# Last batch of an attention with a second probability buffer, an output projection in three portions, and the next stage's scale made earlier

**Trace summary.** The page is one execution under the profiler, slowest core; times in us unless marked ns, Lnnn a source line. Parts: engine busy times, 40 slices in busy tenths (PEclk is TensorE's granted clock), DMA queues, the critical chain, the costliest instruction groups (busy, mean ns, idle before and its releaser), DMA issues. The chain is left out here.

```text
span 1517.3 us, 28850 instructions
## 1 busy us (share of the span) xinstructions
PE 1364.2 (90%) x11489; PEld 924.3 (61%) x11489; DVE 1173.8 (77%) x1923; ACT 1021.1 (67%) x1592; POOL 73.7 (5%) x238
## 2 busy tenths in 40 slices
PE   2596999999999999999999999999999999549777
PEld 2464677667766776677667766776667666435343
DVE  7746788778878887788878887888787777537878
ACT  2637876788678767786787678767776666526770
POOL 0000000100010001000100010000000000000015
PEclk9698999999999999999999999999999999778999
DMA  7015567756675676567665676567664776544222
GB/s 275 8 53 98 94 116 142 140 107 117 140 139 107 117 149 130 113 110 157 129 118 109 148 139 117 109 140 133 125 114 81 136 156 116 102 113 158 50 72 73
DMA packets 493856, 180.13 MB, mean 119 GB/s; under 512 B 468988, under 2 KB 471852, under 8 KB 492700
## 3 DMA queue, kind: packets, MB, share of 16 engines
q1 hardware_dynamic: 493724, 178.29, 57.5%
HBM read 46.92 MB, written 13.89 MB: 40 GB/s over the span
## 5 line engine op out<-in xcount | busy, mean ns | idle before, releaser
L782 ACT ACTIVATE p_parts<-probs,linv 112x974 f16<-112x974 f32 x256 | 278.5, 1106 | 132.1 <-DMA p_t<-p_parts 115.7
L915 DVE SCALAR_TENSOR_TENSOR p_parts<-probs,linv,p_parts 112x974 f16<-112x974 f32 x256 | 305.7, 1229 | 31.5 <-ACT p_parts L782 31.1
L774 ACT ACTIVATE probs<-sc,nbias,scales 112x974 f32<-112x974 f32 x256 | 295.4, 1161 | 42.2 <-DVE p_parts L915 37.7
L904 DVE TENSOR_REDUCE mx<-sc 112x2 f32<-112x1948 f32 x128 | 279.6, 2185 | 54.5 <-PE sc L711 51.1
L641 PE MATMUL pj<-wkv_hi,xt_hi 128*128 128x256 f16 x1024 | 280.8, 274 | 0.0
L642 PE MATMUL pj<-wkv_lo,xt_hi 128*128 128x256 f16 x1024 | 280.3, 274 | 0.0
L643 PE MATMUL pj<-wkv_hi,xt_lo 128*128 128x256 f16 x1024 | 280.2, 274 | 0.0
L641 PE MATMUL pj<-xt_hi,wkv_hi 128*128 128x487 f16 x512 | 190.8, 373 | 0.8 <-DVE xt_lo L880 0.4
L642 PE MATMUL pj<-xt_lo,wkv_hi 128*128 128x487 f16 x512 | 190.3, 372 | 0.0
L643 PE MATMUL pj<-xt_hi,wkv_lo 128*128 128x487 f16 x512 | 189.4, 370 | 0.0
L726 PE MATMUL ob<-p_t,v_hi 128*64 128x224 f16 x2048 | 161.4, 262 | 6.3 <-DVE o_lo L920 6.3
(11 more groups left out here) (175 smaller groups left out, 2179.2 us busy)
## 6 DMA issues: line engine op xcount, KB each, us to landing
rows<-in_ctx SPq DMA_DIRECT2D x8, 1280.0 KB
kv_raw<-in_L_xcond_Wkv SPq DMA_DIRECT2D x4, 1024.0 KB, 8.9
p_t<-p_parts SPq DMA_TRANSPOSE x256, 4.6
rows<-in_x SPq DMA_DIRECT2D x8, 448.0 KB
x_res<-in_x SPq DMA_DIRECT2D x8, 448.0 KB, 3.9
x_scratch<-x_res SPq DMA_DIRECT2D x8, 448.0 KB, 4.2
xn_scratch<-x_res SPq DMA_DIRECT2D x8, 448.0 KB, 4.1
rows<-xn_scratch SPq DMA_DIRECT2D x8, 448.0 KB, 7.4
```

The lines of the kernel that those rows point to most:

```text
L774: nc.scalar.activation(probs[0:QT, a, :].rearrange("q (n k) -> q n k", n=2), sc[0:QT, a, :, 0:KH], ACT.Exp, bias=nbias[0:QT, a:a + 1], sca ...
L782: nc.scalar.activation(p_parts[0:QT, a, 0, 0:KEYS], probs[0:QT, a, :], ACT.Copy, scale=linv[0:QT, a:a + 1]).then_inc(p_hi_done, 1)
L904: nc.vector.tensor_reduce(mx[0:QT], sc[0:QT, :, :, 0:KH], AX.XY, ALU.max).then_inc(mx_ready, 1)
L915: nc.vector.scalar_tensor_tensor(p_parts[0:QT, a, 1, 0:KEYS], probs[0:QT, a, :], linv[0:QT, a:a + 1], p_parts[0:QT, a, 0, 0:KEYS], ALU.mul ...
```

**Old kernel.**

| | before |
|---|---|
| median of 3 runs | 1516.38 us |
| profiled execution, its own time | 1519.05 us |
| its span in the profile | 1517.3 us |
| mean granted TensorE clock | 0.966 |
| TensorE busy, 300 to 700 us | 391.08 of 400 us, clock 1.00 |
| TensorE busy, 1300 to 1320 us | 10.26 of 20 us, clock 0.67 |
| TensorE busy, 1320 to 1340 us | 12.07 of 20 us, clock 0.69 |
| TensorE busy, 1340 to 1360 us | 8.07 of 20 us, clock 0.82 |
| transpose of probabilities, issue to landing | 4.6 us (median of 256) |

**Task.**

```python
B, SQ, CTX, D, HEADS, DH = 8, 224, 750, 512, 16, 64
# attention of the normalised x on (normalised context, itself), 8 batches
q  = lat @ Wq.T                       # lat: [8, 224, 512] -> [8, 224, 1024]
kv = concat(ctx, lat) @ Wkv.T         # 974 keys
w  = softmax(q @ k.T / sqrt(64))
x  = x + (w @ v) @ Wo.T
# feed-forward with fake quantisation: ONE scale for all of its input
xn = layernorm(x)
a_scale = sigmoid(clip_x) * max(abs(xn)) / 127      # maximum over all 8 batches
xq = clip(round(xn / a_scale), -128, 127) * a_scale
h  = fake_quant(silu(xq @ Wg_q.T) * (xq @ Wu_q.T))  # w_gate, w_up: 1408 x 512
x  = x + h @ Wd_q.T
```

**Change tried.** Three things, all at the end of the attention. (1) From step 112 on, odd steps use a second buffer for `probs` and `p_parts`, laid over the half of `xt_hi` and `xt_lo` that the last batch leaves free; the exponentials and the high half wait for the step before last. The transposing DMA gets a wait for the transpose of the same head one step before. (2) The output projection of the last batch goes in portions: pairs 0 to 4 before the weighting of pair 6, pair 5 behind it, pair 6 before the weighting of pair 7, pair 7 at its old place; before it was pairs 0 to 6 before the weighting of pair 7. (3) For the last batch the largest absolute value of the normalised rows is worked out from each row's maximum and minimum, mean and deviation; it is shared over the partitions and made into `a_scale` and `a_inv` in the attention's block, and the feed-forward's own sharing of it goes. The store of the last normalised rows waits for the normalising alone.

```diff
+        spare_parts = xt_hi[:, B % 2].rearrange("p (a h) k -> p a h k", a=2)
+        spare_probs = xt_lo[:, B % 2].rearrange("p (a h) k -> p a (h k)", a=2).bitcast(F32)[:, :, 0:KEYS]
...
+        def spare(ts):
+            return ts >= LAST_BATCH and ts % 2 == 1
+        def buffer_before(ts):
+            if ts < LAST_BATCH + 2:
+                return None if spare(ts) or ts == 0 else ts - 1
+            return ts - 2
...
                 def turn_probs(ts, a):
                     sp.wait_ge(p_lo_done, 2 * ts + a + 1)
+                    if ts >= LAST_BATCH:
+                        sp.wait_ge(p_turned[a], 16 * ts)
...
                         if u[0] == "P":
-                            if u == ("P", B - 1, PAIRS - 1):
+                            for p, c0, c1 in ((PAIRS - 2, 0, PAIRS - 3), (PAIRS - 1, PAIRS - 2, PAIRS - 1)):
+                                if u == ("P", B - 1, p):
+                                    for j in range(2):
+                                        project(("W", B - 1, j), c0, c1)
+                            weigh(*u[1:])
+                            if u == ("P", B - 1, PAIRS - 2):
                                 for j in range(2):
-                                    project(("W", B - 1, j), 0, PAIRS - 1)
-                            weigh(*u[1:])
+                                    project(("W", B - 1, j), PAIRS - 3, PAIRS - 2)
...
+                pe.wait_ge(top_spread, 1)
+                nc.tensor.matmul(ob[:, 0:P], t["ones"][:], t["spread"][:], start=True, stop=True).then_inc(tops_shared, 1)
...
                 def exponent(ts, a):
                     act.wait_ge(bias_ready, ts + 1)
-                    if ts:
-                        act.wait_ge(p_lo_done, 2 * ts + a - 1)
+                    before = buffer_before(ts)
+                    if before is not None:
+                        act.wait_ge(p_lo_done, 2 * before + a + 1)
...
                 def high_part(ts, a):
                     act.wait_ge(linv_ready, ts + 1)
-                    if ts:
-                        act.wait_ge(p_turned[a], 16 * ts)
+                    before = buffer_before(ts)
+                    if before is not None:
+                        act.wait_ge(p_turned[a], 16 * (before + 1))
...
+                def last_top():
+                    q = slice(0, QT)
+                    nc.vector.tensor_reduce(y_far[q, 0, :], x_res[q], AX.X, ALU.max)
+                    nc.vector.tensor_reduce(y_far[q, 1, :], x_res[q], AX.X, ALU.min).then_inc(far_ready, 1)
+                    dve.wait_ge(far_ready, 1)
+                    nc.vector.tensor_tensor(y_far[q, 0, :], y_far[q, 0, :], y_neg_mean[q], ALU.add)
+                    c.link(nc.vector.tensor_tensor(y_far[q, 1, :], y_far[q, 1, :], y_neg_mean[q], ALU.add))
+                    c.link(nc.vector.scalar_tensor_tensor(y_far[q, 0, :], y_far[q, 1, :], -1.0, y_far[q, 0, :], ALU.mult, ALU.max))
+                    dve.wait_ge(y_rstd_ready, B)
+                    c.link(nc.vector.tensor_tensor(y_far[q, 0, :], y_far[q, 0, :], y_rstd[q], ALU.mult))
+                    c.link(nc.vector.tensor_reduce(y_top[q], y_far[q, 0, :], AX.X, ALU.max))
+                    dve.wait_ge(x_topped, B)
+                    c.link(nc.vector.tensor_tensor(t["x_top"][q], t["x_top"][q], y_top[q], ALU.max))
+                    nc.vector.tensor_scalar(t["spread"][:], ident[:], t["x_top"][:], None, ALU.mult).then_inc(top_spread, 1)
+                    scale, inv = t["a_scale"][:, 0:1], t["a_inv"][:, 0:1]
+                    dve.wait_ge(tops_shared, 1)
+                    c.link(nc.vector.tensor_reduce(scale, ob[:, 0:P], AX.X, ALU.max))
+                    c.link(nc.vector.tensor_tensor(scale, scale, t["sig"][:, 0:1], ALU.mult))
+                    c.link(nc.vector.tensor_scalar(scale, scale, 1.0 / QMAX, TINY, ALU.mult, ALU.max))
+                    nc.vector.reciprocal(inv, scale)
...
-                act_scale(0, t["x_top"][:])
```

More of the change, by code:

```diff
@@ L93, in build @@
         t = {name: ctx.enter_context(nc.sbuf_tensor(name, shape, F32)) for name, shape in (
-            ("ident", [P, P]), ("magic", [P, 1]), ("w_scale", [P, 2 * NI + C]), ("x_top", [P, 1]), ("sig", [P, 2]),
+            ("ident", [P, P]), ("magic", [P, 1]), ("w_scale", [P, 2 * NI + C]), ("x_top", [P, 1]), ("sig", [P, 2]), ("ones", [P, P]), ("spread", [P, P]), ("a_scale", [P, 2]), ("a_inv", [P, 2]),
             ("x_res", [P, 2, D]))}
@@ L440 @@
 FIRST_STEP, LAST_STEP = -16, 16 * B + 8
+LAST_BATCH = 16 * (B - 1)
 SPLIT_BY_ACT = "KQVX"
@@ L485, in attention @@
             sb("y_" + n, [P, 2], F32) for n in ("var", "bits", "seed", "neg_half", "neg_mean", "square", "rstd", "nmr"))
-        y_top = sb("y_top", [P, 1], F32)
+        y_top, y_far = sb("y_top", [P, 1], F32), sb("y_far", [P, 2, 2], F32)
         w_raw = x_res[:, 0, :]
@@ L506, in attention @@
         y_seeded, y_rstd_ready, y_normed = sem("y_seeded"), sem("y_rstd_ready"), sem("y_normed")
-        y_top_ready, x_topped = sem("y_top_ready"), sem("x_topped")
+        y_top_ready, x_topped, top_spread, tops_shared, far_ready = sem("y_top_ready"), sem("x_topped"), sem("top_spread"), sem("tops_shared"), sem("far_ready")
         use_of, hi_of = {}, {}
@@ L515, in attention, with parts_of, probs_of @@
                         hi_of[u] = len(hi_of)
+        def spare(ts):
[4 more added lines that the diff above has]
+            return ts - 2
+        def parts_of(ts):
+            return spare_parts if spare(ts) else p_parts
+        def probs_of(ts):
+            return spare_probs if spare(ts) else probs
         def bank_of(u):
@@ L544, in turn_probs @@
                     sp.dma_start_transpose(p_t[:, slot, a, :, j * QT:(j + 1) * QT],
-                                           p_parts[0:QT, a, :, :].rearrange("q a k -> q (a k)")).then_inc(p_turned[a], 16)
+                                           parts_of(ts)[0:QT, a, :, :].rearrange("q a k -> q (a k)")).then_inc(p_turned[a], 16)
                 def load_next_rows(b):
@@ L559, in store_normed @@
                 def store_normed(b):
-                    sp.wait_ge(x_topped, b + 2)
+                    if b < B - 1:
+                        sp.wait_ge(x_topped, b + 2)
+                    else:
+                        sp.wait_ge(y_normed, 2 * B)
                     sp.dma_start(xn_dram[b].rearrange("(j p) d -> p j d", p=QT), x_res[0:QT]).then_inc(xn_stored, 16)
@@ L615, in _ @@
             def _(pool):
+                nc.gpsimd.memset(t["ones"][:], 1.0)
                 nc.gpsimd.tensor_copy(identb[:], ident[:]).then_inc(consts, 1)
@@ L771, in exponent @@
                     act.wait_ge(bias_ready, ts + 1)
-                    if ts:
-                        act.wait_ge(p_lo_done, 2 * ts + a - 1)
-                    nc.scalar.activation(probs[0:QT, a, :].rearrange("q (n k) -> q n k", n=2), sc[0:QT, a, :, 0:KH], ACT.Exp,
+                    before = buffer_before(ts)
+                    if before is not None:
+                        act.wait_ge(p_lo_done, 2 * before + a + 1)
+                    nc.scalar.activation(probs_of(ts)[0:QT, a, :].rearrange("q (n k) -> q n k", n=2), sc[0:QT, a, :, 0:KH], ACT.Exp,
                                          bias=nbias[0:QT, a:a + 1], scale=scales[0:QT, SIGMA:SIGMA + 1],
@@ L779, in high_part @@
                     act.wait_ge(linv_ready, ts + 1)
-                    if ts:
-                        act.wait_ge(p_turned[a], 16 * ts)
-                    nc.scalar.activation(p_parts[0:QT, a, 0, 0:KEYS], probs[0:QT, a, :], ACT.Copy,
+                    before = buffer_before(ts)
+                    if before is not None:
+                        act.wait_ge(p_turned[a], 16 * (before + 1))
+                    nc.scalar.activation(parts_of(ts)[0:QT, a, 0, 0:KEYS], probs_of(ts)[0:QT, a, :], ACT.Copy,
                                          scale=linv[0:QT, a:a + 1]).then_inc(p_hi_done, 1)
@@ L791, in normalise_result @@
                     act.wait_ge(y_rstd_ready, b + 1)
+                    if b == B - 1:
+                        act.wait_ge(far_ready, 1)
                     for j in range(2):
@@ L914, in low_part @@
                     dve.wait_ge(p_hi_done, 2 * ts + a + 1)
-                    nc.vector.scalar_tensor_tensor(p_parts[0:QT, a, 1, 0:KEYS], probs[0:QT, a, :], linv[0:QT, a:a + 1],
-                                                   p_parts[0:QT, a, 0, 0:KEYS], ALU.mult, ALU.subtract).then_inc(p_lo_done, 1)
+                    nc.vector.scalar_tensor_tensor(parts_of(ts)[0:QT, a, 1, 0:KEYS], probs_of(ts)[0:QT, a, :], linv[0:QT, a:a + 1],
+                                                   parts_of(ts)[0:QT, a, 0, 0:KEYS], ALU.mult, ALU.subtract).then_inc(p_lo_done, 1)
                 def weighed(b, p):
@@ L935, in others @@
                             result_deviation(u[1])
+                            if u[1] == B - 1:
+                                last_top()
                         elif u[0] == "H":
-                            result_top(u[1])
```

(29 more changed lines are left out.)

**After the run.** Run time went down by 1.3%.

The changed kernel takes 1496.09 us (median of 4 runs, 1495.56 to 1499.27) against 1516.59 us before (4 runs); the ratio is 0.9874, with a 95% interval of 0.986 to 0.9889. That is 19.1 us less by the ratio and 20.5 by the medians, where 15.6 were forecast; the time lies in the forecast range. The profiled execution after took 1496.37 us, with a span of 1494.6 us.

A forecast was written before the change was run, and what follows sets the result against it. TensorE was taken to bound the kernel up to the last batch, then a loop through ScalarE's exponentials. Buffers 6 to 7, output projection 6 to 7 and scale 2.4 us sum to 15 to 16 us less: 1500.8 us, range 1495 to 1507.

The forecast's parts named there:

- short waits buy nothing while TensorE is busy: Up to the last batch: TensorE is busy nearly all the time, so shorter waits elsewhere gain nothing there.
- The loop of the last steps: Last batch's end: two buffers remove waits of 1.31 us per step and 1.78 us before last rounding; 6 to 7 us.
- nearly lost to a value projection: One of about five last steps at 1.0 to 1.3 us gains little, as ScalarE awaits a value projection in order.
- The output projection: Last batch: 30 of 42 matmuls before pair 6's weighting, 12 before the last, end the last weighting 6 to 7 us earlier.
- less if the clock stays low: Caveat on the output projection's 6 to 7 us: the gain shrinks if TensorE's clock stays low in that stretch.
- The scale: Normalising to feed-forward's first rounding: extremes run during GpSimd's deviation, small steps overlap normalising; about 2.4 us less.
- The way to the slow side: New DMA-queue wait serialises a step's transposes; 16 steps take 10.3, not 8.9 us each: 1529 us; slower by over 0.2%: 0.02.

The follow-up runs named there:

- the two other kernels with the old code there: Kernel before with only the output projection's portions: 1508.91 us; kernel before with only the normalised rows' group loads moved behind the last step: 1512.39 us.

**Why the direction and the range held, and which terms were wrong.**

The forecast was 1500.8 us (1495 to 1507) and the measured time 1496.1: right in direction and inside the range, by a sum of three terms of which two were mis-sized in opposite ways. Along the path of the traces the buffers gave 15.6 us where 6 to 7 were forecast, the output projection in portions gave 2.2 beside them where 6 to 7 were forecast, and the scale 3.1 where 2.4 were. That the total came out near is partly luck.

**Main cause.** The second buffer for the probabilities is what makes the kernel faster. With both buffers alone it took 1502.3 us against 1517.6 before (ratio 0.9894, by which it is 16 us), most of the 19 to 20 us of the whole change. Both halves of the buffer are needed: with only the f16 halves doubled the kernel gained 10.5 us, with only the exponentials doubled 2.3, with both doubled 16. ScalarE works in its order of instructions, so removing one of its two waits in a step moves part of the time to the other: with only the exponentials doubled, the wait for the low half was gone, and the two waits for the transposing DMA in the last full step were 3.8 us instead of 2.8.

**The forecast that short waits buy nothing while TensorE is busy.** This step failed. The forecast counted a gain in about five last steps alone and 0 us in the steps before them, where TensorE has projections to do; the measured gain from step 114 to step 123 of the attention (the last batch is steps 112 to 127) is 5.4 us (84.0 to 78.7 us). The row was there to be read: in 1220 to 1240 us TensorE was busy 17.79 of 20 us at a granted clock of 0.91, and ScalarE's rounding waited 19.1 us in 14 places for the transposing DMA between 1195 and 1285 us. The cause was narrowed by a run: with only the 1.8 MB of loads of normalised rows, issued in the third step of the batch, moved to its end, the kernel before took 4.7 us less and the stretch took 80.2 us. The second buffer hides that stall; what it gained beyond it in these steps, some 1.5 us of path, was not pulled apart.

**The loop of the last steps.** The mechanism was right: the last step went from 8.94 to 7.75 us, the 1.2 us of the low half. The size was too small. Four steps (123 to 127) gave 7.8 us, or 6.4 when measured against the two other kernels with the old code there, and 1.3 us came in front of the last rounding, where the forecast had 6 to 7 for all; 1.1 us more came between the last rounding and the last weighting's result. Steps 124 and 126 gained 2.2 us each, not 1.2 (8.9 to 6.7 and 8.7 to 6.5): the rounding's wait for the DMA and the exponentials' wait for the low half are in series, and the forecast counted only one of them in a step. With only the f16 halves doubled both of these steps took 7.7 us, so each wait was worth about one microsecond. One step the forecast took for nearly lost to a value projection. It went from 11.44 to 9.23 us in these two traces, but it took 9.78 in both other kernels with the old code there, against which it gained 0.5; on this the forecast was about right.

**The output projection.** Forecast 6 to 7 us for moving most of it ahead of the last weightings, "less if the clock stays low". Alone, the portions gave just that (7.0 us of path, 8.7 us in time, ratio 0.9943), but beside the buffers only 2.2 us. 1.1 us of what was missing the buffers had already gained in the same stretch. The other 3.8 us is this: the last weighting began 10.8 us after the last rounding instead of 8.7, after 3.12 us of idle TensorE, and it ran mostly at the lower level of the granted clock, 4.2 us at 0.58 instead of 2.5 at 1.00. In both traces with buffers and portions together the DMA queue stood nearly still for 1 to 1.5 us among the last transposes (4 to 6 GB/s instead of about 200), which fits the late start; no run shows that it is the whole of it. The Trainium skill describes the second part in its page "TensorE: Matmul & The Clock Gate", section "HAM oscillation — how this bites in real kernels": a long enough wait for a DMA between bursts of matmuls puts the engine back to half rate. The traces agree: 0.58 after 3.12 us of idle time, 1.00 after 2.37.

**The scale.** Forecast 2.4 us, measured 3.1: from normalising to the first rounding of the feed-forward it was 6.02 us (1354.87 to 1360.89) and is 2.93 (1336.08 to 1339.01). It stood at 6.0 in every kernel that kept the old scale. The two reductions of 1.21 us end at 1334.7, before GpSimd's deviation is ready at 1336.1, and so cost nothing. This part wasn't run alone.

**The way to the slow side.** It held that the new wait in front of each transpose would make the two transposes of a step run one after the other and cost over 1 us a step. That misread the wait: it is for the transpose of the same head one step before, and puts the two of one step in no order. The last sixteen steps took 6.5 to 11.0 us each after the change and a transpose 4.7 us to land, so the wait is nearly always over when it is reached. With that wait taken out of the whole change the kernel took 1498.1 us, not less than with it (1496.1). Up to the last weighting's result the path was the same within 0.2 us; behind it that trace lost 1.3 us more, with TensorE still at half clock in the projection.

**What stays open.** Why the DMA queue stood still among the last transposes. It is not peculiar to the changed kernel: the trace of the kernel before has 11 such holes between 1000 and 1345 us and the one after 14, and each of the 25 begins within about 1 us of a transfer of instructions on another queue (20 KB beside the last transposes after the change). But more than half of these transfers leave no hole, as one at 1335 us in the kernel before, with the queue at 215 GB/s, and no run took the transfers away. It is the likely trigger, not a proven cause. Open too is whether the 3.8 us would come back if the last transposes landed on time, and whether the hole falls on them in every execution, as each kernel has one trace.

**What to carry to other kernels.**

An engine that is "90% busy" over a batch can still have a hole of 2 us in one stretch of 20; read the busy time in short stretches, and look at what DMA runs there, before a wait elsewhere is called free. When two waits of an in-order engine follow each other in a loop, price the change by removing both: one alone may return only a fraction (10.5 and 2.3 us against 16 here). Work moved ahead of a last wait frees that wait, but the engine then idles into it, and if its clock falls, part of the gain goes back.

**What the runs showed of the hardware that was not expected.**

- 1.8 MB of plain loads beside the transposing DMAs cost the kernel before 4.7 us. The DMA share of the 16 engines was 0.86 and 0.66 in 1200 to 1220 and 1220 to 1240 us with them, and 0.67 and 0.59 with them moved away.
- The queue of the transposes stood nearly still for 1.5 us with packets open (share 4.29, then 4 GB/s), and one transpose took 6.8 us to land where the median is 4.7. Holes of this kind are in the trace of the kernel before too, 11 between 1000 and 1345 us, each within about 1 us of a transfer of instructions.
- TensorE's granted clock was 1.00 in the stretch after an idle time of 2.37 us and 0.58 in the stretch after one of 3.12 us, which took 1.7 us more for the same weighting.
